# Where the first two normalized tiles of the second pass are loaded, and into which buffer

## The edit

Two new buffers, hTa0 and hTa1, hold the hT tiles 0 and 1. They lie in the memory of att0 and att1, which are written only after the query matmuls of the same tile. Their loads are issued inside A1, in the step of SyncE's loop for t = 24, each as one transfer of 256 KB. At the end of A1 SyncE loads the tiles 2 and 3 into hT0 and hT1 (under the same waits for the buffer), where it loaded 0 and 1 before. The loads of tiles 2 and 3 that followed the stores of y 0 and y 1 are dropped. Nothing that is computed changes.

```diff
-    att = [A(f"att{i}", [P, D], F32) for i in range(2)]
+    _as, _ae = nc.bump_sbuf(2 * D * 4, "left", align_bytes=128)
+    att = [nc.alloc_sbuf_tensor_at(f"att{i}", [P, D], F32,
+                                   offset=_as + i * D * 4) for i in range(2)]
+    hTa = [nc.alloc_sbuf_tensor_at(f"hTa{i}", [P, D], BF16,
+                                   offset=_as + i * D * 4) for i in range(2)]
...
-            if t + 2 < NT:
+            if t >= 2 and t + 2 < NT:
                 em.wait(sync, "pA2", (t, "mm_q"))
                 em.wait(sync, f"dHS{(t + 2) % 4}", t + 2)
...
         elif tag == "a2_p_q":
             bk, pv = it[2]
-            em.wait(pe, f"dHL{t % 2}", t)
-            em.wait(pe, f"dHLh{t % 2}", t)
+            if t < 2:
+                em.wait(pe, f"dHLa{t}", t)
+            else:
+                em.wait(pe, f"dHL{t % 2}", t)
+                em.wait(pe, f"dHLh{t % 2}", t)
+            hsrc = hTa[t] if t < 2 else hT[t % 2]
             em.wait(pe, pv[0], pv[1])
...
-                last = pe.matmul(pb[bk][:], hT[t % 2][:, kk * P:(kk + 1) * P],
+                last = pe.matmul(pb[bk][:], hsrc[:, kk * P:(kk + 1) * P],
...
+            if t == max(6, NT - 8) and NT > 8:
+                for c in (0, 1):
+                    em.wait(sync, f"dHS{c}", c)
+                    em.dma(sync, f"dHLa{c}", c, hTa[c][:],
+                           hscr[c * P:(c + 1) * P, :])
...
-        for c in range(min(2, NT)):
-            lastu = ((NT - 1 - c) // 4) * 4 + c
+        for c in (2, 3):
+            if c >= NT:
+                break
+            b = c % 2
+            lastu = ((NT - 1 - b) // 4) * 4 + b
             em.wait(sync, "pA1", (lastu, "mm_v"))
-            em.wait(sync, f"dHS{c}", lastu)
-            em.dma(sync, f"dHL{c}", c, hT[c][:, 0:HID],
+            em.wait(sync, f"dHS{b}", lastu)
+            em.dma(sync, f"dHL{b}", c, hT[b][:, 0:HID],
                    hscr[c * P:(c + 1) * P, 0:HID])
-            em.dma(sync, f"dHLh{c}", c, hT[c][:, HID:D],
+            em.dma(sync, f"dHLh{b}", c, hT[b][:, HID:D],
                    hscr[c * P:(c + 1) * P, HID:D])
```

More of the change, by code:

```diff
@@ L938, in emit_sync @@
         em.dma(sync, "dX2h1", 1, xA[1][:, HID:D], xin[P:2 * P, HID:D])
-        for c in range(min(2, NT)):
-            lastu = ((NT - 1 - c) // 4) * 4 + c
+        if NT <= 8:
+            for c in (0, 1):
+                if c >= NT:
+                    break
+                em.wait(sync, f"dHS{c}", c)
+                em.dma(sync, f"dHLa{c}", c, hTa[c][:],
+                       hscr[c * P:(c + 1) * P, :])
+        for c in (2, 3):
+            if c >= NT:
+                break
+            b = c % 2
+            lastu = ((NT - 1 - b) // 4) * 4 + b
             em.wait(sync, "pA1", (lastu, "mm_v"))
-            em.wait(sync, f"dHS{c}", lastu)
-            em.dma(sync, f"dHL{c}", c, hT[c][:, 0:HID],
+            em.wait(sync, f"dHS{b}", lastu)
+            em.dma(sync, f"dHL{b}", c, hT[b][:, 0:HID],
                    hscr[c * P:(c + 1) * P, 0:HID])
-            em.dma(sync, f"dHLh{c}", c, hT[c][:, HID:D],
+            em.dma(sync, f"dHLh{b}", c, hT[b][:, HID:D],
                    hscr[c * P:(c + 1) * P, HID:D])
```

## What the kernel has to compute

```python
# per batch item; b=8, n=4096, 8 heads of 64
h = layernorm(x)
q, k, v = h @ Wq, h @ Wk, h @ Wv
q = softmax(q, over the 64 of a head) * SCALE
k = softmax(k, over the 4096 tokens)
context = einsum('bhdn,bhen->bhde', k, v)
out = einsum('bhde,bhdn->bhen', context, q)
x = x + layernorm(out @ Wo + bo)

u = layernorm(x)
s = softmax(u @ centroids.T + expert_biases)        # 16 experts
g = the two largest of s, zero elsewhere
routed = einsum('bse,bseo->bso', g, einsum('bsd,eod->bseo', u, Wr) + br)
shared = (einsum('bsd,eod->bso', u, Ws) + sum(bs)) / 2
x = x + layernorm(u + routed + shared)
```

## Baseline

| | before |
|---|---|
| median time of 2 runs | 3134.44 us (3133.34 to 3135.54) |
| the profiled execution's time | 3138.94 us |
| span of its slowest core (core 4) | 3137.3 us |
| spans of the 8 cores | 3097.1 to 3137.3 us |
| TensorE matmul busy | 2444.5 us (78%) |
| VectorE busy | 1577.7 us (50%) |
| ScalarE busy | 113.0 us (4%) |
| matmul of FFN (L887) in the chain that ended last | 55% of the span |

### One profiled run, no edit

One profiled execution on the slowest core, in us unless ns is written; L12 is line 12 of the kernel. 1 busy time (PEld: TensorE's weight loads), 2 busy tenths in 40 slices (PEclk: granted clock), 3 DMA queues, 4 the chain that ended last, 5 costly groups with the idle time before them and its releaser, 6 DMA issues.

```text
span 3137.3 us, 38234 instructions; the slowest of 8 cores (3097.1 to 3137.3 us)
## 1 busy us (share of the span) xinstructions
PE 2444.5 (78%) x11780; PEld 1112.3 (35%) x12014; DVE 1577.7 (50%) x2882; ACT 113.0 (4%) x353; POOL 15.8 (1%) x29
## 2 busy tenths in 40 slices
PE   3252430339999999689999995899999959999995
PEld 1121210113444444234444442344444424444442
DVE  4132330666566644476566445765664454444445
ACT  0000000000000000000000000000000000000000
POOL 0000000000000000000000000000000000000000
PEclk9666665669999999889999997999999979999997
DMA  5989889221444433433444334333433342333334
GB/s 114 128 130 136 137 123 129 76 67 28 93 96 101 97 72 78 111 106 66 98 101 101 78 75 124 94 73 92 102 81 75 77 148 53 76 75 79 76 76 133
DMA packets 678293, 296.34 MB, mean 94 GB/s; under 512 B 632369, under 2 KB 643633, under 8 KB 676948
## 3 DMA queue, kind: packets, MB, share of 16 engines
q1 hardware_dynamic: 672916, 251.86, 32.9%
q0 software_dynamic: 5184, 42.01, 11.9%
HBM read 142.78 MB, written 79.69 MB: 71 GB/s over the span
## 4 chain that ended last, share of the span: by engine, by line
PE 63%; DVE 11%; DMA 10%; DVEq 6%; issue 4%; another core or an unknown queue 4%; SPq 2%; ACT 0%; POOL 0%; ACTq 0%; POOLq 0%
PE pb L887 55%; DMA xA<-xin 8%; DVEq L420 2%; SPq L79 2%; PE pb L832 2%; PE pb L790 2%; PE pb L876 2%; DVEq L64 1%; DVE att L531 1%; DVE ftmp L632 1%; DMA cen_st<-cen 1%; DVEq L528 1%; DVE Dbn L418 1%; DVE ftmp L629 1%
## 5 line engine op out<-in xcount | busy, mean ns | idle before, releaser
L887 PE MATMUL pb<-wrt,uT 128*128 128x512 bf16 x9025 | 2007.9, 380 | 11.8 <-issue 1.2
L887 PEld LDWEIGHTS pb<-wrt,uT 128*128 128x128 bf16 x9216 | 896.1, 98 | 1072.5 <-issue 11.4
L606 DVE SCALAR_TENSOR_TENSOR racc<-pb,gAll,racc 128x512 f32<-128x512 f32 x1024 | 758.3, 750 | 837.6 <-PE pb L887 812.8
L736 PE MATMUL pbT<-eye,hb 128*128 128x128 bf16 x256 | 32.1, 307 | 236.8 <-DVEq L64 236.4
L606 DVE SCALAR_TENSOR_TENSOR racc<-pb,halfc,racc 128x512 f32<-128x512 f32 x128 | 96.1, 750 | 125.0 <-PE pb L887 125.0
L790 PE MATMUL pb<-wqb,hT 128*128 128x512 bf16 x247 | 68.0, 423 | 84.4 <-DMA hT<-hscr 82.5
L736 PEld LDWEIGHTS pbT<-eye,hb 128*128 128x128 bf16 x256 | 24.8, 138 | 242.9 <-issue 242.7
L418 DVE BATCH_NORM_STATS2 Abn<-xA 128x6 f32<-128x512 f32 x32 | 22.2, 693 | 155.1 <-DMA xA<-xin 151.8
L844 PE MATMUL pbT<-eye,ub 128*128 128x128 bf16 x256 | 24.1, 249 | 81.2 <-DVEq L64 81.0
L876 PE MATMUL pb<-eyeblk,uT 128*128 128x512 bf16 x248 | 77.5, 440 | 0.8 <-issue 0.6
L457 DVE CAST vb<-pb 128x512 bf16<-128x512 f32 x32 | 22.2, 694 | 109.9 <-PE pb L763 84.9
(11 more groups left out here) (107 smaller groups left out, 922.3 us busy)
## 6 DMA issues: line engine op xcount, KB each, us to landing
xA<-xin SPq DMA_DIRECT2D x128, 256.0 KB, 5.4
wbf<-wr POOLq DMA_DIRECT2D x16, 2048.0 KB, 41.4
wrt<-wbf SPq DMA_TRANSPOSE x1152, 2.8
yscr<-att SPq DMA_DIRECT2D x32, 512.0 KB, 3.6
yld<-yscr SPq DMA_DIRECT2D x32, 512.0 KB, 4.0
out<-ftmp SPq DMA_DIRECT2D x32, 512.0 KB, 2.8
hscr<-hT SPq DMA_DIRECT2D x32, 256.0 KB, 41.7
hT<-hscr SPq DMA_DIRECT2D x64, 128.0 KB, 4.5
```

Source lines behind the costliest of these rows:

```text
L606: ii = v.scalar_tensor_tensor(rsl, pb[bk][:], gcol, rsl, ALU.mult, ALU.add)
L736: last = pe.transpose(pT[:, kk * P:(kk + 1) * P], hb4[i4][:, kk * P:(kk + 1) * P], eye[:])
L887: last = pe.matmul(pb[bk][:], uT[:, kk * NTOK + tt * P:kk * NTOK + (tt + 1) * P], wrt[par][:, kk * HID:(kk + 1) * HID], start=(kk == 0), s ...
```

## Forecast, written ahead of the run

Transfers were taken to bound the kernel where the change acts, TensorE the rest. A gain of 23 us less 4 us for the early loads gave 19 us: 3134 - 19 = 3115 us, range 3098 to 3130 us.

## Timing with the edit

New time over old: 0.992, so faster.

The changed kernel took 3116.41 us (median of 12 runs; the kernel before 3135.54 us, median of 11). The ratio is 0.992, with a 95% interval of 0.9892 to 0.9947: 25 us off the 3134.44 us of before, with 17 to 34 us in the interval.

A forecast was written before the change was run, and what follows sets the result against it.

The forecast's parts named there:

- not the hole is won, only the piece ahead of the residual add: Between the passes: of TensorE's 82.53 us idle, only 22.5 us of tiles 0 and 1's work is gained; x tiles hold the add.
- the 23 us: First residual add, tiles 0 and 1: moves from 560.45 to about 537 us, everything behind it by some 23 us.
- the 4 us charged for the early loads: Early hT loads: 0.5 MB more among busy DMA engines costs about 4 us at 128 GB/s, charged in full.
- The rival that such loads would set the first pass back by more than the gain: First pass: early loads queued ahead of x loads stall its x waits, costing over 23 us; about 3142 us, no separate chance.
- the second pair follows at once: Second pair's projection: moves from 580.12 to about 557 us; its hT tiles are there by 538 us.
- what follows only starts earlier: The rest of the kernel, bounded by TensorE: only starts earlier, 3134 - 19 = 3115 us.

## Afterwards

### Why the prediction was right, and which terms were mis-sized

**The main cause.** The kernel is faster by 25 us (ratio 0.992, with 17 to 34 us in the interval) because the query projection, the attention, the output projection and the first layernorm of tiles 0 and 1 now run in the hole between the two passes, where TensorE stood idle for 82.5 us. They can, because their tiles are in SBUF when the first pass ends. With the same new buffers, and tiles 2 and 3 still loaded ahead, but the loads of tiles 0 and 1 issued only at the end of the first pass, TensorE's wait was back (80.0 us on the slowest core) and a core took 3116.3 us on average, as before the change (3117.1 us; 3090.4 us with the change).

**Right: not the hole is won, only the piece ahead of the residual add.** The prediction said that the x tiles, which the change doesn't move, would hold the add. After the change VectorE waits 56.4 us for them on the slowest core. With the x tiles loaded early as well, the add came 24.9 us after the first pass instead of 77.6 us (means of eight cores).

**Mis-sized: the 23 us.** The forecast moved the first add from 560.45 to about 537 us, when both x tiles would have landed. The add of tile 0 needs only x tile 0, issued first at 437.70 us; with 97.1 us to landing that is 534.8 us, so the kernel before already held 560.45 - 534.8 = 25.6 us. Measured, over the eight cores, the add moved 26.3 us closer to the end of the first pass (103.9 to 77.6 us).

**Mis-sized: the 4 us charged for the early loads.** It was worked out with the 128 GB/s of the hole, where the engines are full, but the loads run in the first pass. There, 300 to 437 us, the two large queues of the changed kernel take 64.3 + 20.3 = 84.6% of the engines' time. The transfers of that stretch, slowest core after (queue: packets, MB, share; issues with us to landing):

```profile
q0 software_dynamic: 384, 9.96, 64.3%
q1 hardware_dynamic: 5104, 9.28, 20.3%
...
wbf<-wr POOLq DMA_DIRECT2D x7, 2048.0 KB, 40.6
xA<-xin SPq DMA_DIRECT2D x16, 256.0 KB, 40.5
wbf<-ws POOLq DMA_DIRECT2D x2, 2048.0 KB, 87.2
...
hTa<-hscr SPq DMA_DIRECT2D x2, 256.0 KB, 41.5
```

Four times the early bytes, added to the kernel before and used by nothing, cost 5.2 us with a standard error of 2.4 us: 1.3 us for 0.5 MB, if the cost grows with the bytes, and not 4. A second reading agrees. With the early loads but without the load ahead of tiles 2 and 3, a core took 16.7 us less than before from the end of the first pass on (means of eight cores in one execution each), and 17.4 us less as a whole (means over many executions, standard error 2.3 us), so the first pass lost nothing that can be seen. In the profiles it ended later with the early loads, on the mean of eight cores at 445.7 us where it was 438.1 us; but with the loads put late it ended at 431.0 us, so single executions differ by as much without them. The charge was too high; its true size stays open between nothing and about 3 us, and that the free engine share is the reason is argued, not tested. The rival that such loads would set the first pass back by more than the gain is ruled out: the added 2.1 MB cost 15 us at most by the interval.

**The sum.** 26.2 us at the second pair's add, less nothing to about 3 us for the early loads, leaves 23 to 26 us; 0.992 of 3134.44 us is 25.1 us less. The forecast's 23 - 4 = 19 us and 3115 us had the mechanism, and both terms erred in the same direction. The measured 3116.41 us (median of all runs) and 0.992 x 3134.44 = 3109 us lie inside the 3098 to 3130 us. That 3115 us lies so near this median is luck: by the ratio the forecast was 6 us short of the gain.

**Right: the second pair follows at once.** Its query matmuls were forecast near 557 us and started at 552.03 us, with an idle time of 0.22 us before them. What the forecast didn't price is that this rests on the load ahead of tiles 2 and 3: with that half alone taken back, the second pair waited 6.7 us for its tile on the slowest core and came 7.9 us later on the mean of eight cores.

**Right: what follows only starts earlier.** From the second pair's residual add to the end a core takes 2533.8 us before and 2533.3 us after (means of eight).

### What to carry to other kernels

A hole that ends with the landing of one input is worth only the work up to the next input that lands late: list all inputs of the chain behind it, with the landing time of each, before claiming the hole. When a wait is taken off the front of a chain, look at the order of the issuing queue for what now stands before the next pair; here a load moved along with it kept the second pair from coming 8 us later. Don't price added transfers by the rate of a stretch in which the engines are full when they run in another: look at the engine share there, and measure with several times the bytes.

### What the runs showed of the hardware that was not expected

In the first pass, beside the casts, transfers on SyncE's queue take as long as a cast does: 40.5 us for a 256 KB x load and 41.5 us for an hTa load, where one 2 MB cast takes 40.6 us; over the whole kernel the median x load takes 5.5 us. The x loads of the hole, issued from 437.11 us beside the last five casts (issued from 430.87 us on; the last two land 87.2 us after their issue), take 94.7 us. The Trainium skill, "DMA: Bandwidth & Descriptors", section "Queues, rings and completion order", says that each DMA engine takes the queues that have work in turn, a whole packet at a time. The trace agrees with that in kind: from 300 to 437 us a packet of the casts has 9.96 MB / 384 = 26 KB and one of SyncE's queue 9.28 MB / 5104 = 1.8 KB, so a turn each would leave the small packets waiting on the large ones. That is argued from the sizes, and it takes the packets of the profile for those of the page; no run here changed them.

The cores end their first pass at different times, and on different cores from one execution to the next: 416.6 to 452.9 us (last exp(k)) in the profile before, 437.8 to 451.7 us in the one after, 416.1 to 441.7 us with the loads put late. Behind it they take the same time within some microseconds (2530.7 to 2537.1 us from the second pair's add to the end, before). So nearly all of the spread of the spans, 3097.1 to 3137.3 us before, is made in the first pass; what makes it was not tried.
